# Second expert table in two parts, scatters among results, eight row buffers, two banks for the down projection

### What is the reference?

```python
def _cxin_conv(x, a, eps, W, b):              # L = 3 layers
    ax = a @ x
    h = ax + (1.0 + eps[0]) * ax
    for i in range(L):
        h = jax.nn.relu(h @ W[i].T + b[i])
    return h
# gnn: out1, out2 of two inputs with the same adj (4096 x 4096), merged = concat @ Wm.T + bm
gate_scores = jnp.einsum('bsd,ed->bse', x, Wg) + bg
topk_scores, topk_idx = jax.lax.top_k(gate_scores, K)      # K = 2 of E = 8 experts
topk_probs = jax.nn.softmax(topk_scores, axis=-1)
for e in range(E):                                          # D = 128, H = 512
    h = jax.nn.relu(jnp.einsum('bsd,hd->bsh', x, W1[e]) + b1[e])
    y = jnp.einsum('bsh,dh->bsd', h, W2[e]) + b2[e]
    out = out + combine[..., e:e + 1] * y
...
x = x + _L0_gnn_ref(_layernorm(x, axis=-1), L0_gnn_x2, adj, adj, ...)
x = x + _L0_ffn_ref(_layernorm(x, axis=-1)[None], ...)[0]
```

### Which lines change?

The second table is made in two parts: the lengths at the end of VectorE's turn 11, the rest at the end of turn 12. The eight scatters of the last block are issued three, three and two, in turns 11, 12 and 13, before the result stores of each turn. Row buffers go from six to eight, and rows are loaded three turns ahead instead of two (weights stay at two). The down projection alternates between two PSUM banks, and that of the last tile is moved ahead of the return of the tile before. Results are released to POOL in halves of a tile. The tensor `gap_x` of 96 bytes stands ahead of X in SBUF, as the row buffers grow by 2080 bytes. The kept rows are loaded in halves over 16 turns, and the sums of the last two blocks are both loaded by SyncE.

```diff
@@ -69,7 +69,7 @@
 TILES = (TOP * MT + E * EMPTY // TS + SPARE, 1)
 SEG = 2 * E
 WR = 4
-XR = 6
+XR = 8
 YR = 4
 WS = 2 * HID
 BS = 8
@@ -90,12 +90,13 @@
          15: ["norm_b"], 17: ["normT"], 19: ["gates"], 21: ["top_a"], 22: ["top_b"], 24: ["rank"], 26: ["close"]}
 LAST_CHAIN = {0: ["h0"], 1: ["layer1"], 2: ["layer2"], 3: ["layer3"], 4: ["merge"], 5: ["rows"],
               6: ["norm_a", "norm_b"], 7: ["normT"], 8: ["gates"], 9: ["top_a"], 10: ["top_b"],
-              11: ["rank", "close"]}
+              11: ["rank", "close_a"], 12: ["close_b"]}
 ROWS_AHEAD = KT - 6
 TURN_AHEAD = KT - 2
 KEEP_TURN = 20
 SPARE_TURN = 12
 LAST_KEEP_TURN = 8
+ROWS_PARTS = (0, 3, 6, 8)
 SPLIT_W = (30, 33)
 FIRST_CHAIN = {0: ["h0"], 2: ["layer1"], 4: ["layer2"], 7: ["layer3"], 10: ["merge"], 12: ["rows"], 13: ["norm_a"],
                14: ["norm_b"], 16: ["normT"], 18: ["gates"], 20: ["top_a"], 21: ["top_b"], 23: ["rank"]}
@@ -231,6 +232,7 @@
         slotf = sb("slotf", [P, TOP * JT])
 
 
+        gap_x = sb("gap_x", [P, 24])
         with nc.sbuf_tensor("Xh", [P, KT, 2 * D], F32R) as Xh, nc.sbuf_tensor("Xl", [P, KT, 2 * D], F32R) as Xl:
             pass
         yin = sb("yin", [P, BLOCKS, TOP, NB])
@@ -268,6 +270,7 @@
             return ap.rearrange("p (j e) -> p j e", e=E)
 
         sums = [upP, acc]
+        tyP = [ty, acc[1]]
 
 
         small_in = sem("small_in")
@@ -410,15 +413,17 @@
 
             def tiles(i):
 
+                if i + 3 < ALL_TILES:
+                    if i + 3 == FIRST_TILE[1]:
+                        group_ready(1)
+                    load_rows(i + 3)
                 if i + 2 < ALL_TILES:
-                    if i + 2 == FIRST_TILE[1]:
-                        group_ready(1)
-                    load_rows(i + 2)
                     load_weights(i + 2)
-                if FIRST_TILE[1] <= i < FIRST_TILE[1] + BLOCKS:
-                    j = i - FIRST_TILE[1]
+                if FIRST_TILE[1] <= i < FIRST_TILE[1] + 2 * BLOCKS:
+                    j, part = (i - FIRST_TILE[1]) // 2, (i - FIRST_TILE[1]) % 2
+                    at = slice(part * NB // 2, part * NB // 2 + NB // 2)
                     sp.wait_ge(keep_out, 16 * (j + 1))
-                    sp.dma_start(kept[:, j, :], keepd[j, :, 0:NB]).then_inc(kept_in, 16)
+                    sp.dma_start(kept[:, j, at], keepd[j, :, at]).then_inc(kept_in, 16)
                 if i == SETTLED_TILES + 2:
                     stored_by(sp, SETTLED_TILES)
                 if SETTLED_TILES + 2 <= i < SETTLED_TILES + 2 + CLOSED:
@@ -468,6 +473,7 @@
                         for i in range(2):
                             load_rows(i)
                             load_weights(i)
+                        load_rows(2)
                     if tile is not None and tile >= 0:
                         tiles(tile)
 
@@ -477,7 +483,8 @@
             for b in range(CLOSED):
                 store_out(b)
             stored_by(sp, ALL_TILES)
-            load_sums(sp, CLOSED)
+            for b in range(CLOSED, BLOCKS):
+                load_sums(sp, b)
             for b in range(CLOSED, BLOCKS):
                 store_out(b)
             sp.wait_ge(out_dma, 16 * BLOCKS)
@@ -540,18 +547,19 @@
                 pool.wait_ge(rows_made, 4 * j + 3)
                 nc.gpsimd.tensor_scalar(goal[:, :, :], goal[:, :, :], float(NB), None, ALU.add).then_inc(rows_made, 1)
 
-            def scatter(j):
-
-                pool.wait_ge(slots_done, j + 1)
-                for p in range(TOP * JT):
+            def scatter(j, first=0, last=TOP * JT):
+
+                if first == 0:
+                    pool.wait_ge(slots_done, j + 1)
+                for p in range(first, last):
                     pool.indirect_dma_start(
                         out=slot_rows[:, :], in_=rowsrc[p // JT][:, p % JT, :], in_offset=None,
                         out_offset=bass.IndirectOffsetOnAxis(ap=slots[:, p:p + 1], axis=0)).then_inc(scattered, 16)
 
             def give_back(i):
 
-                pool.wait_ge(t_out, i + 1)
                 for a in range(TA):
+                    pool.wait_ge(t_out, TA * i + a + 1)
                     pool.indirect_dma_start(
                         out=result_rows[:, :], in_=tyr[:, i % YR, a * D:a * D + D], in_offset=None,
                         out_offset=bass.IndirectOffsetOnAxis(
@@ -576,10 +584,12 @@
                 if j == CLOSED - 1:
                     pool.wait_ge(empty_out, 16 * SPARE)
                     name_empty(TOP * N, EMPTY, EA)
+            ranked = [i for _, _, stages, i in plan(BLOCKS) if "rank" in stages][0]
             for _, _, stages, i in plan(BLOCKS):
-                if "rank" in stages:
+                if i == ranked:
                     pool.wait_ge(empty_out, 16 * (SPARE + E))
-                    scatter(BLOCKS - 1)
+                if ranked <= i < ranked + len(ROWS_PARTS) - 1:
+                    scatter(BLOCKS - 1, *ROWS_PARTS[i - ranked:i - ranked + 2])
                 if i >= 2:
                     give_back(i - 2)
                 if "normT" in stages:
@@ -705,16 +715,16 @@
 
             def down_tile(i):
                 pe.wait_ge(t_relu, 2 * i + 2)
-                wait(pe, t_y, i)
+                wait(pe, t_y, i - 1)
                 for c in range(HC):
                     at = slice((c % 2) * TS, (c % 2) * TS + TS)
-                    last = pe.matmul(ty[:, 0:TS], wbuf[:, i % WR, HID + c * P:HID + c * P + P],
+                    last = pe.matmul(tyP[i % 2][:, 0:TS], wbuf[:, i % WR, HID + c * P:HID + c * P + P],
                                      th[:, i % 2 * 2 + c // 2, at], start=c == 0, stop=c == HC - 1)
                 last.then_inc(t_down, 1)
 
             def return_tile(i):
                 pe.wait_ge(t_y, i + 1)
-                wait(pe, t_out, i)
+                wait(pe, t_out, TA * i)
                 for a in range(TA):
                     last = pe.transpose(back[:, a * P:a * P + P], tyT[:, i % 2, a * P:a * P + P], ident[:, :])
                 last.then_inc(t_rows, 1)
@@ -724,11 +734,13 @@
                     turn_tile(i + 1)
                 if 0 <= i < ALL_TILES:
                     up_pair(i, 0)
+                if i == ALL_TILES:
+                    down_tile(i - 1)
                 if i >= 2:
                     return_tile(i - 2)
                 if 0 <= i < ALL_TILES:
                     up_pair(i, 1)
-                if 1 <= i <= ALL_TILES:
+                if 1 <= i < ALL_TILES:
                     down_tile(i - 1)
 
             def body(b, par, turns):
@@ -737,7 +749,7 @@
                     pe.wait_ge(small_split, 3)
                 for g, _, stages, tile in turns:
                     for name in stages:
-                        if name not in ("h0", "norm_a", "norm_b", "top_b", "close"):
+                        if name not in ("h0", "norm_a", "norm_b", "top_b", "close", "close_a", "close_b"):
                             stage(name, b - 1)
                     if g is not None:
                         gnn(b, par, g)
@@ -849,7 +861,7 @@
             def sum_tile(i):
                 wait(act, t_rows, i - 1)
                 act.wait_ge(t_down, i + 1)
-                nc.scalar.activation(tyT[:, i % 2, :], ty[:, 0:TS], ACT.Identity,
+                nc.scalar.activation(tyT[:, i % 2, :], tyP[i % 2][:, 0:TS], ACT.Identity,
                                      bias=wbuf[:, i % WR, WS + HC:WS + HC + 1]).then_inc(t_y, 1)
 
             def tiles(i):
@@ -892,9 +904,6 @@
             bodies(act, body)
             for i in range(FULL_TILES, ALL_TILES + 2):
                 tiles(i)
-            stored_by(act, ALL_TILES)
-            for b in range(CLOSED + 1, BLOCKS):
-                load_sums(act, b)
 
 
         @block.vector
@@ -1050,7 +1059,7 @@
                     if isinstance(j, int) and j == BLOCKS - 2:
                         nc.vector.tensor_copy(ends_at[:, :], nextslot[0:1, :]).then_inc(ends_known, 1)
                 elif name == "close":
-                    close_full() if j < BLOCKS - 1 else close_rest()
+                    close_full()
 
             table_steps = [0]
 
@@ -1108,20 +1117,23 @@
                                                op0=ALU.mult, op1=ALU.add)
                 nc.vector.tensor_copy(tab[0][:, 1, :], each(0)).then_inc(tables, 1)
 
-            def close_rest():
-
-                n = GROUP_TILES[1]
-
-                def each(i):
-                    return tt[:, i, 0:n]
-
-                ge, ge_moves = (passed[:, i, :].rearrange("p (i e) -> p i e", e=SEG) for i in range(2))
+            def close_lengths():
+
                 then(nc.vector.tensor_tensor(tokens, nextslot[:, :], bases[:, :], ALU.subtract))
                 then(nc.vector.tensor_tensor(wide_m[0][:, :, :], tall(tokens, [P, E, MT]), steps_of[:, :, :], ALU.is_gt))
                 then(nc.vector.tensor_reduce(whole, wide_m[0][:, :, :], AX.X, ALU.add))
                 then(nc.vector.tensor_tensor(lens[:, E:SEG], whole, closed, ALU.subtract))
```

(24 more changed lines are left out.)

### What did one profiled run look like?

How to read it: one execution, slowest core, us unless ns; L and a number is a source line. 1 busy time by engine, 2 the same in 40 slices (tenths; PEclk the granted TensorE clock), 3 DMA queues, 4 the chain that set the end, 5 groups by cost and what they waited for, 6 DMA issues and landing times.

```text
span 626.3 us, 9921 instructions
## 1 busy us (share of the span) xinstructions
PE 586.3 (94%) x2936; PEld 485.3 (77%) x2936; DVE 383.8 (61%) x1032; ACT 388.8 (62%) x753; POOL 199.5 (32%) x210
## 2 busy tenths in 40 slices
PE   8888999999999999999999999999999789999890
PEld 7565887887887888788788877878887679888770
DVE  6788766657667665765755677566455734444373
ACT  5776574665476566647556654755877657777560
POOL 3334501321400240131123016012254575555452
PEclk9999999999999999999999999999999989999996
DMA  8664654555654565565467665457667647867794
GB/s 310 228 235 150 200 171 158 180 173 178 184 177 164 159 211 167 183 179 174 152 178 218 180 189 200 153 172 226 215 201 234 199 141 239 291 227 238 220 327 152
DMA packets 46204, 124.27 MB, mean 198 GB/s; under 512 B 7152, under 2 KB 13040, under 8 KB 46160
## 3 DMA queue, kind: packets, MB, share of 16 engines
q1 hardware_dynamic: 41328, 113.84, 57.7%
q0 software_dynamic: 4544, 9.38, 4.1%
q10 hardware_dynamic: 288, 0.52, 0.2%
HBM read 106.02 MB, written 17.69 MB: 198 GB/s over the span
## 4 chain that ended last, share of the span: by engine, by line
PE 60%; DVE 13%; DMA 10%; ACT 6%; issue 6%; POOL 3%; SPq 2%; POOLq 0%; DVEq 0%; ACTq 0%
PE acc L595 8%; PE up L595 8%; PE acc L596 8%; PE acc L597 8%; PE up L596 8%; PE up L597 8%; DMA results<-tyr,xr 4%; DVE Al L903 4%; DMA wbuf<-wraw 3%; PE ty L711 3%; PE lay L596 2%; PE lay L597 2%; PE lay L595 2%; DMA xr<-slots 2%; POOL results L555 2%
## 5 line engine op out<-in xcount | busy, mean ns | idle before, releaser
L903 DVE TENSOR_TENSOR Al<-raw,Ah 128x512 fp32r<-128x512 f32 x256 | 181.7, 730 | 69.8 <-ACT Ah L757 68.4
L757 ACT ACTIVATE Ah<-raw 128x512 fp32r<-128x512 f32 x256 | 157.6, 631 | 81.6 <-PE up L597 42.1
L595 PE MATMUL up<-Ah,Xh 128*128 128x512 f32 x256 | 102.4, 400 | 6.0 <-DVE Al L903 5.1
L555 POOL DMA_INDIRECT results<-tyr,xr x78 | 81.0, 1038 | 79.0 <-DVE tyr L1155 66.0
L595 PE MATMUL acc<-Ah,Xh 128*128 128x512 f32 x256 | 102.3, 400 | 2.4 <-DVE Al L903 2.1
L547 POOL DMA_INDIRECT slots<-rowsrc,slots x64 | 67.6, 1056 | 104.6 <-DVE slots L1049 82.9
L597 PE MATMUL up<-Ah,Xl 128*128 128x512 f32 x256 | 100.0, 391 | 0.0
L597 PE MATMUL acc<-Ah,Xl 128*128 128x512 f32 x256 | 100.0, 391 | 0.0
L596 PE MATMUL acc<-Al,Xh 128*128 128x512 f32 x256 | 100.0, 390 | 0.0
L596 PE MATMUL up<-Al,Xh 128*128 128x512 f32 x256 | 99.9, 390 | 0.0
L711 PE MATMUL ty<-th,wbuf 128*128 128x256 f32 x312 | 74.4, 382 | 0.0
(11 more groups left out here) (171 smaller groups left out, 862.3 us busy)
## 6 DMA issues: line engine op xcount, KB each, us to landing
raw<-adj_l SPq DMA_DIRECT2D x127, 512.0 KB, 3.6
wbuf<-wraw SPq DMA_DIRECT2D x39, 516.0 KB, 3.9
xr<-slots SPq DMA_DIRECT2D x39, 130.0 KB, 3.0
yin<-results SPq DMA_DIRECT2D x14, 256.0 KB, 4.7
slots<-empty SPq DMA_DIRECT2D x8, 390.0 KB, 5.1
xraw<-x_rows SPq DMA_DIRECT2D x8, 256.0 KB, 4.0
x2raw<-x_rows SPq DMA_DIRECT2D x8, 256.0 KB, 4.2
xres<-x_rows SPq DMA_DIRECT2D x8, 256.0 KB, 4.5
```

The lines of the kernel that those rows point to most:

```text
L555: pool.indirect_dma_start(out=result_rows[:, :], in_=tyr[:, i % YR, a * D:a * D + D], in_offset=None, out_offset=bass.IndirectOffsetOnAxis ...
L595: pe.matmul(ps, wh, ih, start=start, stop=False)
L757: return nc.scalar.activation(dst, src, ACT.Copy)
L903: return nc.vector.tensor_tensor(dst, src, f(hi), ALU.subtract)
```

### How fast was the old version?

| | |
|---|---|
| time, median of 3 (range) | 629.73 us (627.77 to 630.77) |
| profiled execution, time / span | 628.12 us / 626.3 us |
| TensorE (PE) busy | 586.3 us, 94% of the span |
| VectorE (DVE) / ScalarE (ACT) / POOL busy | 383.8 / 388.8 / 199.5 us |
| mean granted TensorE clock | 0.985 |
| chain that ended last | PE 60%, DVE 13%, DMA 10%, ACT 6%, issue 6%, POOL 3% |
| load of one tile's weights, issue to landing (median) | 3.9 us |
| load of one tile's rows, issue to landing (median) | 3.0 us |
| read-back of half of one block's results (256 KB), issue to landing (median) | 4.7 us |

### What did the forecast say?

TensorE was taken as the bound in the 39 expert tiles. Net 1 to 2 us around the second table, 2 to 3 for late waits, about 1 earlier and nothing in the tail: together 4 to 6, so 625.0 us, range 620.0 to 630.0.

### Faster or slower?

The edit hardly moved the run time (+0.43%).

The kernel after takes 631.02 us (median of 20 runs, 629.40 to 635.52) against 628.79 us before (median of 20, 626.03 to 631.42): the ratio is 1.0043, with a 95% interval of 1.0028 to 1.0058. It is slower by about 0.4%. The profiled execution took 631.11 us, with a span of 629.3 us, 3.0 us more than the span before.

The account below looks back on a forecast made before the run.

Parts of the forecast that it names:

- The stall at the table: Turn 11, second table built on VectorE: tile 13's transposes wait 3.68 us; splitting the table should remove this.
- Mostly given back five tiles later: Last scatter ends near 510 us, restart near 518 against 519.8; of some 7 to 8 us, 1 to 2 remain.
- The slower end: Second group's load holds SyncE, tiles 16 to 18 come late, TensorE at half clock: near 633 us; slower 0.12.
- Late waits for rows: Late in the tile stage, row waits like the 1.98 us at 592 shrink; all such waits give 2 to 3 us.
- Waits before the second table (turn 11): Earlier waits in the tile stage, before turn 11, give about 1 us.
- The tail: End of kernel: the earlier last down projection gains nothing, as POOL's last four result issues are in the way.

### Why was the prediction wrong?

It said 625.0 us, with 620 to 630, and a gain of 4 to 6 us. The kernel after took 631.02 us against 628.79.

**The step that failed, and the main cause: a term that the sum put at nothing.** The sum was made of the expert tiles alone and took the graph convolution, the first 440 us, as unchanged, without a reason. But eight row buffers instead of six, with the 96-byte gap, move X, the stationary operand of the convolution's 1,536 matmuls, by 2,176 bytes, and these matmuls then come every 232 ns instead of every 227 (median). From one such matmul to the next that adds up to 6.5 us, and the first expert tile starts 6.4 us later. With a wider gap alone in the kernel after, so that X lay again as before relative to a multiple of 512 bytes, it took 624.91 us, 0.9960 of before (0.9935 to 0.9985); with X moved by 128 bytes and nothing else in the kernel before, it took 634.18 us, 1.0109 (1.0053 to 1.0166). What matters is the distance between stationary and moving operand: with the adjacency operands moved by the same 128 bytes as X, the step was 227 ns again.

The net loss of 2.2 us needed a second cost as well, the spreading of the scatters. With the scatters in one piece again and X left in its slow place the kernel took 627.05 us, 0.9982 of before (0.9957 to 1.0008), no longer clearly slower or faster. The place of X is the larger of the two (6.1 us against 4.0), and the one that the prediction did not have.

**The clue was in the diff.** A tensor of padding ahead of X may say that the place of X matters. The prediction did not mention it. Padding to a multiple of 128 kept one property of the old place and lost another, that X and the adjacency operands lay a multiple of 256 bytes apart.

**The stall at the table would go: right.** In the kernel before, the row transposes of tile 13 (numbers count from nought, so the 14th tile) wait 3.68 us while VectorE builds the second table. In the kernel after that wait is gone, and tiles 13 to 15 each start 3.6 us behind the tile before.

**Mostly given back five tiles later: right mechanism, wrong size.** The prediction said that with results among the scatters POOL ends the last scatter near 510 us; that the row load of the first tile in the second table, which waits for all eight scatters, then holds up the weights of tile 16 behind it in SyncE's queue; and that TensorE restarts near 518 us against 519.8 before. It counted 1 to 2 us of net gain between the 13th and the 19th tile; measured was a loss of 1.4 us. Less the 5.5 us by which the 13th tile was late, the last scatter ended at 510.0, as forecast, and the restart came at 519.3, against 519.5 before. Two terms were mis-sized. From the end of the last scatter to the restart it took 9.3 us instead of 8, with 4.6 us for the weights instead of 3.9. And behind the restart TensorE ran at a mean granted clock of 0.65, so that the 19th tile started 5.1 us later, against 3.5 us before; the prediction named the slow clock but gave it no time. With the eight scatters in one piece again, and all else as after, the 19th tile came 4.1 us earlier and the kernel took 627.05 us. So the spreading of the scatters by itself costs about 4 us. What the order in SyncE's queue, rows ahead of weights, costs on its own was not run.

**The slower end that it named came in part, and is not what made the loss.** It gave a slower end a chance of 0.12, and saw it near 633 us if rows and weights of tiles 16 to 18 came late and TensorE ran at half clock behind that. Waits of 3.2 us for rows and 4.5 us for weights did come. But with X put back alone this stall stayed, the 19th tile 10.8 us behind the 18th, and the kernel was faster than before.

**Late waits for rows, 2 to 3 us: right, if anything larger.** From the 19th to the 39th tile the time fell by 4.1 us; TensorE waits for rows once in the whole stage instead of eight times. In four runs of the kernel before with tensors moved and nothing else changed, this stretch took 76.3 to 77.2 us (77.5 in the kernel before itself), and in all three runs with the change 73.4 to 73.6, so the gain is 2.7 to 4.1 us. The eight buffers and the earlier load were not run apart from the rest.

**Waits before the second table (turn 11), about 1 us: of the right size, but not clear of the scatter between runs.** The stretch from the 1st to the 13th tile became 0.83 us shorter. It took 50.5 to 51.5 us in the five runs without the change and 50.4 to 50.7 us in the three with it. **The tail, nothing: right**, with +0.09 us.

With X in a fast place the kernel took 624.91 us, near the 625.0 us of the forecast, but that is partly luck. The forecast started from 629.73 us, and the kernel before, measured beside this run, took 627.88: the gain was 3.0 us and not 4 to 6. Of the terms, the one for the 13th to the 19th tile was some 3 us too hopeful, and the one for the late waits up to 1.6 us too careful. The stage that was not read made the result.

### What carries over to other kernels?

A buffer that grows moves every tensor allocated behind it: list the addresses before and after, and look above all at the operands of the matmuls that fill the kernel, here in the first 440 us, far from the change. Compare the step between matmuls of the stage that should not have changed first; 5 ns in 227 is invisible in busy shares (94% in both kernels) and is worth more (6.4 us) than any single wait in the tile stage (4.5 us). And when a load waits for a whole set of transfers, spreading that set among other work makes the load later: here the last scatter started 5.4 us later for it. Send such a set in one piece. That the load should not stand ahead of others that are needed sooner is read from the chain of waits alone, and was not run.

### What did the runs show of the hardware that was not expected?

In streams of 128x128 weight loads and 512-column fp32r matmuls at the full clock, the step is 227 ns where the SBUF offsets of stationary and moving operand differ by a multiple of 256 bytes, and 231 to 232 ns where they differ by 128 more. Seven layouts of X and Ah and two of the layer weights and their inputs keep to this. In the last 2 us before the first tile, with no write to the adjacency operands left, the steps are still 227 and 233 ns. Only distances that are multiples of 128 were tried for these matmuls. The 256-column matmuls of the tiles, with steps of 117 to 120 ns before and after, were not tested for it: the change moved them from 96 to 128 above a multiple of 256, and no run has them at a multiple of 256.

The Trainium skill, page "TensorE: Matmul & The Clock Gate", section "Step-by-step: what each phase is for", says that weight loads and the streamed operand have independent read ports, so that loading the next weights takes no read bandwidth from the running matmul. The seven layouts show that the place of the two operands matters all the same: by place alone the step differs by 5 ns, 2%. Whether the two reads get in each other's way, no run shows; why the place matters stays open.
